# A written order of steps for the first eight and last six turns of a gated attention and mixture-of-experts layer

## The edit

The turns of the first part become one program written out step by step. Steps of the first eight turns (`FIRST`) and of the last six (`LAST`) stand in a free order over several items; 18 middle turns run a new `ORDER`, in which "+1" or "-1" shifts a step by an item. The weights of stage A are waited for in three groups, K, Q and V, each where it is first used. Two of the memsets of the value tiles stand ahead of everything on DVE, the rest no longer wait for weights. The folding of the value biases becomes a step of its own (`W.fold`) that takes a bank instead of `sums`. Four waits are added for the free order (at `C.yT` on ACT; at `B.pv`, `D.pv` and `C.v` on PE).

```diff
-
-    def __init__(self, items, peeled, body, lag, order, pools, late=None, pace=1.0):
...
+class Written(Plan):
...
+    def __init__(self, items, lag, order, pools, begin, end, first, last, once=""):
+        order = [s.partition("-") if "-" in s else s.partition("+") for s in order]
+        order = [(s, int(sign + n) if n else 0) for s, sign, n in order]
+        super().__init__(items, items, 1, lag, [s for s, _ in order] + [s for s in first if s[0] in once], pools)
+        self.program, done = [], {s: 0 for s in self.order}
+        for s in first:
+            self.add(s, done)
+        for b in range(begin, end):
+            for s, ahead in order:
+                assert b - lag[s[0]] + ahead == done[s]
+                self.add(s, done)
+        for s in last:
+            self.add(s, done)
...
+    def add(self, step, done):
+        self.program.append((done[step] + self.lag[step[0]], step))
+        done[step] += 1
+
+    def run(self, eng, do):
+        for b, s in self.program:
+            do(Turn(self, b, None, s))
...
 ORDER = [
-    "N.ln", "A.xT", "A.k0", "B.s0", "F.oN", "A.k1", "A.q", "E.oN", "X.max", "A.v0", "E.aT", "C.yT", "C.bias",
-    "M.max0", "F.aT", "E.out", "X.mT", "N.load", "B.s1", "F.out", "F.load", "F.res", "B.pv0", "M.max1", "E.norm",
-    "C.qk0", "C.qk1", "M.max2", "B.pv1", "E.xT", "D.s", "E.gate", "C.v", "E.pick", "B.s2", "F.norm", "F.shift",
-    "E.send", "A.v1", "D.pv", "M.max3", "B.pv2", "E.rank", "M.mT"]
-
-LATE = {
-    "A.k0": 0.59, "A.xT": 0.89, "A.q": 1.04, "A.k1": 1.13, "A.v0": 1.16, "M.max0": 1.20, "M.max1": 1.26,
-    "M.max2": 1.28, "M.max3": 1.54, "A.v1": 1.72, "M.mT": 1.74, "B.s0": 2.00, "B.pv0": 2.26, "B.s1": 2.33,
-    "B.pv1": 2.62, "B.s2": 2.76, "B.pv2": 2.89, "F.oN": 3.08, "F.load": 3.25, "F.aT": 3.30, "F.out": 3.35,
-    "F.res": 3.46, "F.shift": 3.46, "F.norm": 3.59, "C.yT": 3.95, "C.qk0": 4.36, "C.bias": 4.43, "C.qk1": 4.47,
-    "C.v": 4.69, "X.max": 5.14, "X.mT": 5.39, "D.s": 5.66, "D.pv": 5.80, "E.oN": 6.03, "E.aT": 6.21, "E.out": 6.31,
-    "E.norm": 6.51, "E.xT": 6.63, "E.gate": 6.68, "E.pick": 6.75, "E.rank": 6.82, "E.send": 7.09}
-PACE = 1.00
-
-ATTENTION = Plan(
-    NB, NB, 1, {"N": 0, "A": 1, "M": 1, "B": 2, "F": 3, "C": 4, "X": 5, "D": 5, "E": 6},
+    "B.pv2-1", "F.norm-1", "B.s0", "A.k1", "F.oN", "A.xT", "X.max", "A.q", "E.send-2", "E.oN", "A.v0", "X.mT",
+    "C.bias", "E.aT", "M.max0", "F.aT", "F.shift", "E.out", "B.s1", "F.out", "A.v1", "M.max1", "C.yT", "B.pv0",
+    "M.max2", "C.qk0", "E.norm", "M.max3", "F.load+1", "C.qk1", "C.v", "E.xT", "D.s", "E.gate", "M.mT", "A.k0+1",
+    "F.res+1", "E.pick", "B.s2", "N.ln", "E.rank", "B.pv1", "N.load", "D.pv"]
+
+FIRST = """
+    N.ln A.k0 S.set S.mask N.load A.xT N.ln A.k1 A.q M.max0 A.xT A.k0 M.max1 A.v0 M.max2 A.v1 N.load M.max3 A.q M.mT
+    A.k1 B.s0 A.v0 B.s1 W.fold M.max0 B.pv0 B.pv1 M.max1 B.s2 N.ln A.k0 M.max2 A.v1 N.load A.xT M.max3 A.q A.k1 M.mT
...
+    B.pv1 N.ln D.pv F.res""".split()
+LAST = """
+    F.load F.norm N.load E.send B.s0 N.ln F.res N.load B.pv2 A.xT E.oN B.s1 A.q B.pv0 A.k1 N.load F.oN X.max A.v0
+    A.xT A.v1 N.ln F.aT M.max0 E.aT A.q A.k0 M.max1 A.xT B.pv1 X.mT M.max2 C.yT E.out E.send A.k1 M.max3 E.norm
...
+    F.out E.send F.res D.s E.out E.norm F.norm E.send C.qk1 D.pv C.v E.oN X.max C.yT E.aT E.xT C.qk0 X.mT E.gate
+    E.pick D.s E.out C.qk1 E.rank D.pv E.norm E.oN E.send X.max C.bias F.shift E.xT E.aT C.v X.mT E.gate E.out
+    C.bias E.norm E.pick D.s E.rank E.xT E.gate D.pv E.pick E.rank E.oN E.send E.aT E.out E.norm F.shift E.send E.xT
+    E.gate E.pick E.send E.rank""".split()
+BEGIN, END = 8, 26
...
+ATTENTION = Written(
+    NB, {"S": 1, "W": 2, "N": 0, "A": 1, "M": 1, "B": 2, "F": 3, "C": 4, "X": 5, "D": 5, "E": 6},
...
+     "half": (2, {"M.max", "X.max"})}, BEGIN, END, FIRST, LAST, "SW")
...
-        W_COUNTS = {"A": 5, "B": 5, "C": 14}
+        W_COUNTS = {"K": 2, "Q": 2, "V": 1, "B": 5, "C": 14}
...
-                if stage == "A":
-                    square(wxk, io["wxk"]).then_inc(w_loaded["A"], DMA)
-                    column(bxk, io["bxk"]).then_inc(w_loaded["A"], DMA)
-                    column(bxq, io["bxq"]).then_inc(w_loaded["A"], DMA)
-                    square(wxq, io["wxq"]).then_inc(w_loaded["A"], DMA)
-                    square(wxv, io["wxv"]).then_inc(w_loaded["A"], DMA)
+                if stage == "K":
+                    square(wxk, io["wxk"]).then_inc(w_loaded["K"], DMA)
+                    column(bxk, io["bxk"]).then_inc(w_loaded["K"], DMA)
+                if stage == "Q":
+                    square(wxq, io["wxq"]).then_inc(w_loaded["Q"], DMA)
+                    column(bxq, io["bxq"]).then_inc(w_loaded["Q"], DMA)
+                if stage == "V":
+                    square(wxv, io["wxv"]).then_inc(w_loaded["V"], DMA)
...
+                move(t)
+                n = t.item("N")
+                if t.only != "N.load":
+                    return
+                for stage in ("KQV", "BC")[n] if n < 2 else ():
+                    load_weights(stage)
+                if 3 <= n < 3 + E // 2:
...
         def _(dve):
             def prepare():
 
-                dve.wait_ge(consts, 7)
-                for a in "AC":
-                    for k in range(DEEP[a]):
-                        dve.memset(values[a][:, k, :, :, :], 0.0).then_inc(vset, 1)
+                dve.memset(values["A"][:, DEEP["A"] - 1, :, :, :], 0.0).then_inc(vset, 1)
+                for k in range(DEEP["C"]):
+                    dve.memset(values["C"][:, k, :, :, :], 0.0).then_inc(vset, 1)
                 dve.wait_ge(vset, DEEP["A"] + DEEP["C"])
                 for a in "AC":
                     for k in range(DEEP[a]):
                         dve.memset(values[a][:, k, :, :, HD:HD + 1], 1.0).then_inc(vset, 1)
                 dve.wait_ge(vset, RINGS_SET)
+                dve.wait_ge(consts, 7)
                 dve.tensor_copy(expert_ids[:, :], count_up[:, :]).then_inc(vset, 1)
                 dve.wait_ge(vset, RINGS_SET + 1)
                 dve.tensor_scalar(region_of[:, :], expert_ids[:, :], float(REGION), None, ALU.mult).then_inc(vset, 1)
...
-                weights(dve, t, "A", "B", "C")
-                if t.base == ATTENTION.lag["A"]:
-                    prepare()
-                    dve.wait_ge(masked, RT)
-                    dve.tensor_scalar(mask[:, 1:2], mask[:, 0:1], -1.0, 1.0, ALU.mult, ALU.add).then_inc(masked, 1)
-                    dve.wait_ge(masked, RT + 1)
-                for stage, b, bm in (("A", bxq, bxqm), ("C", bsq, bsqm)):
-                    if t.base == ATTENTION.lag[stage]:
-                        for e in range(RH):
-                            dve.tensor_scalar(bm[:, :, e:e + 1], b[:, :].unsqueeze(2), mask[:, e:e + 1], None,
-                                              ALU.mult).then_inc(masked, 1)
-                if t.base == ATTENTION.lag["B"]:
-                    dve.wait_ge(tanh_done, 2)
-                    dve.wait_ge(w_loaded["C"], W_COUNTS["C"] * DMA)
-                    for columns, b in ((bxv_columns, bxv), (bsv_columns, bsv)):
-                        dve.tensor_copy(columns[:, :, :], b[:, :].unsqueeze(2).to_broadcast([P, DC, P])).then_inc(columns_set, 1)
-                    dve.wait_ge(folded, 1)
-                    for i, b in enumerate((bxo, bso)):
-                        dve.tensor_tensor(b[:, :], sums[:, i * D:(i + 1) * D], b[:, :], ALU.add).then_inc(biases_set, 1)
-                    dve.wait_ge(biases_set, 2)
-                    dve.tensor_scalar(bxo[:, :], bxo[:, :], tanh_g[:, 0:1], None, ALU.mult).then_inc(vset, 1)
-                    for out, a in ((ln2_gain, ln2_g), (ln2_shift, ln2_b)):
-                        dve.tensor_scalar(out[:, :], a[:, :], tanh_g[:, 1:2], None, ALU.mult).then_inc(vset, 1)
-                    dve.wait_ge(vset, VSET)
...
+                    if step == "S.mask":
+                        dve.wait_ge(masked, RT)
+                        dve.tensor_scalar(mask[:, 1:2], mask[:, 0:1], -1.0, 1.0, ALU.mult, ALU.add).then_inc(masked, 1)
+                        dve.wait_ge(masked, RT + 1)
+                        weights(dve, "Q")
+                        for e in range(RH):
+                            dve.tensor_scalar(bxqm[:, :, e:e + 1], bxq[:, :].unsqueeze(2), mask[:, e:e + 1], None,
+                                              ALU.mult).then_inc(masked, 1)
+                    elif step == "S.set":
+                        prepare()
+                    elif step == "W.fold":
...
+                        weights(dve, "B", "C")
+                        for e in range(RH):
+                            dve.tensor_scalar(bsqm[:, :, e:e + 1], bsq[:, :].unsqueeze(2), mask[:, e:e + 1], None,
+                                              ALU.mult).then_inc(masked, 1)
+                        for columns, b in ((bxv_columns, bxv), (bsv_columns, bsv)):
```

(133 more changed lines are left out.)

26 lines of the change are left out of this document (18 added, 8 removed).

## The computation

```python
# x: (32, 112, 256), ctx: (32, 375, 256), all f32; 16 heads of 16; 8 experts of 256 -> 512 -> 256
def xattn(q, k, v):                      # "A", "M", "B", "F" in the kernel
    qh, kh, vh = heads(q @ Wq.T + bq), heads(k @ Wk.T + bk), heads(v @ Wv.T + bv)
    probs = softmax(qh @ kh^T / sqrt(16))
    return merge(probs @ vh) @ Wo.T + bo

def ffn(src):                            # "C", "X", "D", "E", then the experts
    x = ln(src + self_attention(src), ln1_g, ln1_b)
    gates = softmax(x @ gW + gb); w = the two largest gates of each row
    moe = sum_e w_e * (relu(x @ W1[e] + b1[e]) @ W2[e] + b2[e])
    return ln(x + moe, ln2_g, ln2_b)

x = x + tanh(g_xattn) * xattn(layernorm(x), ctx, ctx)
x = x + tanh(g_ffn) * ffn(layernorm(x))
```

## The kernel as it stood

| | before |
|---|---|
| median time | 1304.69 us (1304.47 to 1305.03, 3 runs) |
| profiled execution | 1300.12 us, span 1298.3 us |
| PE busy | 1160.2 us (89%) |
| VectorE (DVE) busy | 824.4 us (63%) |
| ScalarE (ACT) busy | 705.4 us (54%) |
| GpSimd (POOL) busy | 266.7 us (21%) |
| chain that ended last | PE 68%, DVE 11%, issue 9%, ACT 5% |
| one exponential, `probs<-quad` (ACT) | 1664 ns, 128 of them |
| one row maximum from `quad` (DVE) | 941 ns, 128 of them |

### Profiler output for the unedited kernel

The page is one execution under the profiler, slowest core; times in us unless marked ns, Lnnn a source line. Parts: engine busy times, 40 slices in busy tenths (PEclk is TensorE's granted clock), DMA queues, the critical chain, the costliest instruction groups (busy, mean ns, idle before and its releaser), DMA issues.

```text
span 1298.3 us, 36573 instructions
## 1 busy us (share of the span) xinstructions
PE 1160.2 (89%) x13088; PEld 861.5 (66%) x13089; DVE 824.4 (63%) x2325; ACT 705.4 (54%) x1218; POOL 266.7 (21%) x371
## 2 busy tenths in 40 slices
PE   5788999999999999999999999999863999999964
PEld 2456666666666666666666666666652999999952
DVE  4345566666766666667666666676662666666667
ACT  2466666666766666666666666666641333333300
POOL 1011112112211121121112211211311222222233
PEclk8899999999999999999999999999985999999989
DMA  5123222211111111111111111110103522222155
GB/s 133 55 57 87 74 72 71 64 31 32 39 31 40 39 39 31 31 32 39 31 43 36 38 32 32 32 39 16 59 16 100 176 70 73 69 69 73 60 186 167
DMA packets 61141, 78.27 MB, mean 60 GB/s; under 512 B 13224, under 2 KB 46120, under 8 KB 60872
## 3 DMA queue, kind: packets, MB, share of 16 engines
q1 hardware_dynamic: 47224, 53.32, 14.4%
q0 software_dynamic: 6096, 15.66, 3.7%
q10 hardware_dynamic: 7680, 7.34, 1.7%
HBM read 51.32 MB, written 24.98 MB: 59 GB/s over the span
## 4 chain that ended last, share of the span: by engine, by line
PE 68%; DVE 11%; issue 9%; ACT 5%; POOL 4%; DMA 2%; SPq 1%; DVEq 0%; POOLq 0%; ACTq 0%
PE quad L1178 11%; PE bank L1339 9%; PE quad L1351 8%; PE bank L1243 7%; PE bank L1168 6%; PE quad L1190 6%; ACT probs L697 5%; PE bank L1285 4%; PE sums L1201 4%; DVE row_max_A L929 3%; PE quad L1187 3%; POOL sent_dram L642 3%; PE bank L1161 3%; PE bank L1201 2%; DVE row_max_A L931 2%
## 5 line engine op out<-in xcount | busy, mean ns | idle before, releaser
L697 ACT ACTIVATE probs<-quad 125x1792 f32<-125x1792 f32 (+1 forms) x128 | 212.9, 1664 | 114.5 <-PE quad L1190 114.5
L929 DVE TENSOR_REDUCE row_max_A<-quad 112x2 f32<-112x750 f32 x128 | 120.4, 941 | 140.2 <-PE quad L1178 136.1
L774 ACT ACTIVATE scored_half<-quad 112x750 bf16<-112x750 f32 (+1 forms) x160 | 131.9, 824 | 76.4 <-PE quad L1178 73.0
L642 POOL DMA_INDIRECT sent_dram<-xm,send_row x64 | 61.7, 964 | 398.6 <-DVE send_row L1002 365.1
L1339 PE MATMUL bank<-tile_inT,tile_w 128*128 128x128 f32 x1008 | 125.3, 278 | 0.3 <-ACT tile_w L806 0.3
L1178 PE MATMUL quad<-kT_A,qT_A 32*112 32x375 f32 x1024 | 116.1, 523 | 8.4 <-DVE row_max_A L929 5.3
L1339 PEld LDWEIGHTS bank<-tile_inT,tile_w 128*128 128x128 f32 x1008 | 119.9, 195 | 0.7 <-ACT tile_w L806 0.7
L1351 PE MATMUL quad<-output_w,hiddenT 128*128 x504 | 119.1, 380 | 0.0
L931 DVE TENSOR_REDUCE row_max_A<-scored_half 112x2 f32<-112x750 bf16 x128 | 118.7, 928 | 0.6
L1095 DVE TENSOR_SCALAR hiddenT<-bank,hidden_b 128x128 f32<-128x128 f32 x252 | 70.9, 344 | 58.0 <-PE bank L1339 58.0
L1243 PE MATMUL bank<-wxv,ctxT 128*125 128x256 f32 x384 | 101.9, 403 | 0.0
(11 more groups left out here) (208 smaller groups left out, 2061.3 us busy)
## 6 DMA issues: line engine op xcount, KB each, us to landing
ctxT<-in_ctxT_dram SPq DMA_DIRECT2D x32, 375.0 KB, 3.3
tile_in<-sent_dram SPq DMA_DIRECT2D x63, 129.0 KB, 2.0
join_in<-kept_dram SPq DMA_DIRECT2D x28, 256.0 KB, 3.3
hidden_w<-in_hidden_w_dram SPq DMA_DIRECT2D x8, 512.0 KB, 4.3
output_w<-in_output_w_dram SPq DMA_DIRECT2D x8, 512.0 KB, 5.1
x_in<-in_x_dram SPq DMA_DIRECT2D x32, 112.0 KB, 2.4
x_res<-in_x_dram SPq DMA_DIRECT2D x32, 112.0 KB, 3.1
kept_dram<-x_shift SPq DMA_DIRECT2D x32, 112.0 KB, 1.9
```

The lines of the kernel that those rows point to most:

```text
L642: pool.indirect_dma_start(out=io["sent"], out_offset=bass.IndirectOffsetOnAxis(ap=send_row[:, k, i:i + 1], axis=0), in_=xm[:, k, i, :], in ...
L697: act.activation(probs[0:rows, t.buffer("probs", step), :, :], quad[0:rows, :, 0:U * T], ACT.Exp, scale=SCALE).then_inc(taken[kind_of(step ...
L774: act.activation(scored_half[:, t.buffer("half", step), 0:RT // 2 * n].rearrange("t (r s) -> t r s", s=n), quad[0:T, RT // 2:RT, 0:n], ACT ...
L929: dve.tensor_reduce(row_max["A"][:, i:P // 2:ROWS], quad[0:T, 0:RT // 2, 0:S], AX_X, ALU.max).then_inc(taken[kind], 1)
```

## A guess before measuring

The prediction took TensorE to bound the part that changes; 8 + 6 in the head, 8 in the middle and 8 in the tail made 30 us off 1304.69, so 1275 us, range 1256 to 1297 us.

## On the chip

Change in run time: -4.5%.

The changed kernel takes 1244.28 us (median of 4 runs, 1242.62 to 1245.07) against 1304.58 us of the kernel before in the same comparison: a ratio of 0.9549, 95% interval 0.9526 to 0.9572, or some 60 us less. That is outside the forecast range, whose lower end was 1256 us; the gain is twice the forecast's 30 us.

A forecast was written before the change was run, and what follows sets the result against it.

The forecast's parts named there:

- What bounds the kernel: Part that changes: TensorE bounds it, busy 150.56 of 160 us in the middle, leaving about 1.7 us a turn to win.
- The gain can come from TensorE's idle time alone: Head, middle turns and tail: every engine's work is only moved, so only TensorE's idle time can yield the 30 us.
- Head, forecast at 14 us: First 96 us: same work reached some 8 us earlier, plus 6 us of idle time filled by other items' steps.
- Middle, 16 us won at one wait minus 8 lost at another: 18 turns: covering the maxima transposition's 0.92 us wait wins 16 us; half given back behind B.s1, so 8.
- Tail, 8 us: Near the end: 8.9 us more TensorE idle than steady; last item's chain stays serial, so 8 us over the tail.
- The strongest way to the other side: 18 middle turns: quad waits cost some 2 us each, 36 lost against 30 won, about 1311 us; slower, chance 0.08.

## Looking back

### Why the forecast had the direction right and half the size

**The main cause.** The kernel became 60 us faster because TensorE's head, all that comes ahead of the ninth turn, takes 160.1 instead of 193.8 us of the profile for the same work; the middle gives 16.2 us and the tail 7.5 us. In the head it is above all the free order over several items: with that alone put back into turns the kernel took 1266.87 us, 22.6 us more; with the set-up alone put back (memsets behind the loads, one wait for all weights) 1252.89 us, 8.6 us more; with both put back 1276.04 us, 31.8 us more, and the head was at 193.1 us again. Of the head's 33.7 us, 24.4 are idle time of TensorE and 9.3 are busy time, at a granted clock of 0.95 before and 1.00 after.

**What bounds the kernel: right.** TensorE bounds the attention part. After the change it is busy 482.62 of 502.32 us in the middle, and most of the gain came where it had stood idle or slow.

**"The gain can come from TensorE's idle time alone": wrong.** For the work up to the first expert matmul TensorE's busy time fell from 889.6 to 876.7 us, by 9.3 us in the head and 6.3 us in the middle (in the tail it rose by 2.7). The rows of the first 64 us had a granted clock of 0.84, and it was passed over: the clock was 0.50 from 17 to 22 us, behind 3.5 us in which TensorE stood idle, and again from 34.4 to 39.6 us, behind 6.4 us of which it stood idle for half. Busy time at half clock is time to be won like idle time. With matmuls that nobody needs in the idle gaps of the kernel before, the clock stayed at 1.00 and the kernel took 5.0 us less. The Trainium skill, in "TensorE: Matmul & The Clock Gate", section "What's actually happening", says that the clock's ratio is set by how busy TensorE has lately been; the trace agrees, with 0.50 behind 3.5 idle microseconds and 1.00 where 2.4 of them were filled.

**Head, forecast at 14 us: the term that failed.** It was put at 8 us for an earlier start and 6 us for waits filled with other items' steps. These causes were named rightly (the masked bias that ScalarE's first drain waited for, made behind the memsets; empty places that other items' steps fill), but the sum took only 8 of the 15.3 idle microseconds of the first 32 us and 6 of the next 64, left out the slow clock, and stopped at 96 us. It also took the idle time of the steady part, 1.9 us in 32, for a floor. At equal work the changed kernel was ahead by 14 us when the kernel before stood at 33 us, by 26 us at 96 us, and by 33.7 us at 193.8 us. So the first 32 us gave some 14 and not 8, the next 64 some 12 and not 6, and the last 98 us, which were not counted, some 7. There the kernel before was idle for 7.7 us, hardly more than in its steady part; the free order goes below that floor, with 0.6 us idle from 96 us to the end of its head. Over the whole head it leaves 11.0 of 35.4 idle microseconds.

**Middle, 16 us won at one wait minus 8 lost at another: the size of the idle time came out by luck.** The wait of 0.92 us a turn at the transposition of the row maxima did go, 16.6 us in 18 turns. That its distance to the last maximum does it was shown by moving the transposition back: with no step between, TensorE waited 2.6 us a turn and the kernel took 1296.97 us; with one step of 0.98 us between, 1.6 us and 1282.03 us. But the new wait ate all of it, 16.5 us and not 8, and it stands not behind the second score step as forecast: it stands at the row maxima of the self attention behind the first score step, whose exponential starts late. What was won net, 9.9 us of idle time, comes from two waits that the forecast did not name (for a normalised attention result, 6.6 us in 18 turns, and for the quad ahead of a score step, 6.4), less 3.2 us of other new ones. The other 6.3 us are in TensorE's busy time (27.2 to 26.8 us a turn) at a granted clock of 1.00 in both, and no run here tells where they come from.

**Tail, 8 us: right in size.** It gave 7.5 us: TensorE is idle 10.2 us less and busy 2.7 us more, at a granted clock of 0.92 instead of 0.94. The last item's chain stayed serial, and TensorE is still busy for only 18.92 of 32 us near the end. That part was read from the traces alone and not run by itself.

**The strongest way to the other side** was 2 us more in each middle turn from new waits for the quad. It did not come to that: the waits for the quad grew from 0.35 to 0.92 us a turn, and a middle turn takes 27.9 instead of 28.8 us. That an order can cost as much was shown at another wait: the transposition moved right behind the last maximum cost 52.7 us in all, some 2.9 us a turn.

### What to carry to other kernels

Where a software pipeline fills, add up all the time that the bounding engine loses, idle and slow together, and not only in the first stretches or in excess of the steady part: here 35 idle microseconds and 9 at low clock were spread over 194 us, and an order of steps that is free over several items, with an earlier start, won 33.7 us of them. A granted clock below 1.00 in a stretch's row is itself a term of the sum. In a steady turn, what decides is how much work of the bounding engine stands between a product and the step that needs another engine's answer to it; one step moved by a few places cost 53 us, part of it at a slower clock.

### What the runs showed of the hardware that was not expected

The first matmuls of the program were slow although the granted clock reads 1.00 from 8.5 to 13.5 us: eight passes of the key projection took 4.57 us in the kernel before, and 2.70 us when matmuls had run ahead of them (timeline of the kernel before, then of the one with extra matmuls):

```profile
8.93 4.57 PE L1168 MATMUL bank<-ctxT,wxk 128*128 128x375 f32 x8
```

```profile
10.07 2.70 PE L1168 MATMUL bank<-ctxT,wxk 128*128 128x375 f32 x8
```

In 17 of the 18 middle turns of the changed kernel ScalarE's drain of the weighted values starts 1.75 to 2.5 us after the recorded end of the matmuls that it waits for, and with it comes late the exponential for which the row maxima of the self attention wait (timeline of a middle turn):

```profile
383.24 0.97 PE L1275 MATMUL sums<-probs,values_A 125*32 125x112 f32 x32
...
385.16 0.94 POOL L708 DMA_INDIRECT sent_dram<-xm,send_row  x1 [0.30 <-issue]
...
385.98 0.54 ACT L855 ACTIVATE outT_F<-sums 128x448 f32<-128x448 f32 x1 [2.09 <-remote]
...
386.88 1.66 ACT L763 ACTIVATE probs<-quad 125x1792 f32<-125x1792 f32 x1 [0.35 <-remote]
...
388.59 1.05 PE L1252 MATMUL quad<-kT_C,qT_C 32*112 32x112 f32 x32 [1.11 <-ACT probs L763]
```

In the kernel before the same drain starts 0.07 us after them:

```profile
392.65 0.97 PE L1201 MATMUL sums<-probs,values_A 125*32 125x112 f32 x32
393.69 0.54 ACT L785 ACTIVATE outT_F<-sums 128x448 f32<-128x448 f32 x1
```

The ends of matmuls are modelled in these records. What delays the release is open; no run was made for it. That three groups of these small matmuls stand in a row in the new order is not enough: in the first middle turn the same three follow each other, and the drain starts 0.07 us after them. What differs there is GpSimd: its two transfers of an item's rows (`sent_dram`) start only after that drain, at 163.21 us, while in the 17 other turns the drain starts between 0.15 us ahead of the end of the second transfer and 0.65 us behind it. That the transfers cause the delay is not shown. The first middle turn is also the one in which the row maxima of the self attention do not wait for the exponential (waits of TensorE in all 18 middle turns: total, times, longest):

```profile
PE quad L1252 <- ACT probs L763: 16.5, 17, 1.1
```
